# Second edge pass of a four-layer graph network: the products as 64x64 tiles, four at a time

**Profile.** One profiled execution on the slowest core, in us unless ns is written; L12 is line 12 of the kernel. 1 busy time (PEld: TensorE's weight loads), 2 busy tenths in 40 slices (PEclk: granted clock), 3 DMA queues, 4 the chain that ended last, 5 costly groups with the idle time before them and its releaser, 6 DMA issues. The chain is left out here.

```text
span 4328.3 us, 65784 instructions
## 1 busy us (share of the span) xinstructions
PE 3344.0 (77%) x20105; PEld 1485.8 (34%) x20105; DVE 3769.3 (87%) x6296; ACT 2147.9 (50%) x4398; POOL 1865.8 (43%) x3682
## 2 busy tenths in 40 slices
PE   5665555566499999999982999999999995177176
PEld 2111111212144444444431444444444442122122
DVE  8999999899788888888888888888888886898898
ACT  6999987576243434444432444444444442075076
POOL 0100555000577777777751666666666665000000
PEclk9989888677699999999995999999999997589589
DMA  4763999765255555555540333333333332545544
GB/s 162 303 261 146 330 354 359 237 203 184 84 143 151 142 140 143 150 143 142 142 113 17 92 92 92 93 92 94 92 92 93 93 93 66 209 178 193 185 169 179
DMA packets 373210, 675.88 MB, mean 156 GB/s; under 512 B 74685, under 2 KB 274941, under 8 KB 361217
## 3 DMA queue, kind: packets, MB, share of 16 engines
q1 hardware_dynamic: 297392, 559.11, 39.3%
q0 software_dynamic: 39568, 78.78, 6.7%
q10 hardware_dynamic: 35904, 33.79, 2.6%
HBM read 399.80 MB, written 271.65 MB: 155 GB/s over the span
## 5 line engine op out<-in xcount | busy, mean ns | idle before, releaser
L735 POOL DMA_INDIRECT arena<-h_table,srci x808 | 784.6, 971 | 302.1 <-issue 204.4
L830 PE MATMUL banks<-arena 128*128 128x500 bf16 x1440 | 421.3, 425 | 285.6 <-DVE arena L1482 229.9
L1773 DVE TENSOR_TENSOR arena<-banks,arena 128x1024 f32<-128x1024 f32 x404 | 493.7, 1222 | 63.3 <-PE banks L934 56.0
L1886 DVE TENSOR_TENSOR arena<-banks,arena 128x512 f32<-128x512 f32 x808 | 518.6, 684 | 32.3 <-PE banks L1037 8.7
L1894 DVE TENSOR_TENSOR arena<-banks,arena 128x512 f32<-128x512 f32 x808 | 517.0, 681 | 1.3 <-PE banks L1043 1.3
L1167 ACT ACTIVATE arena<-arena,h 128x128 bf16<-128x128 f16 x1440 | 454.6, 387 | 81.9 <-DVEq L1398 41.0
L1326 ACT ACTIVATE arena<-banks 64x256 f32<-64x256 f32 x808 | 305.2, 378 | 337.7 <-PE banks L1069 330.7
L1057 PE MATMUL banks<-arena 128*64 128x256 f32 x3232 | 438.5, 392 | 0.5 <-DVE arena L1896 0.5
L1043 PE MATMUL banks<-arena 64*128 64x512 f32 x1616 | 436.3, 618 | 0.9 <-DVE arena L1894 0.9
L940 PE MATMUL banks<-arena 128*64 128x256 f32 x3232 | 427.4, 385 | 0.0
L1470 DVE TENSOR_SCALAR arena<-arena,agg 128x500 bf16<-128x500 f16 x1440 | 416.5, 367 | 0.2 <-DVE h L1462 0.2
(11 more groups left out here) (302 smaller groups left out, 6387.2 us busy)
## 6 DMA issues: line engine op xcount, KB each, us to landing
arena<-c_flat SPq DMA_DIRECT2D x75, 1562.5 KB, 6.8
slots<-arena SPq DMA_DIRECT2D x90, 1000.0 KB, 4.3
arena<-hs_dump SPq DMA_DIRECT2D x404, 128.0 KB
arena<-mask_rows SPq DMA_DIRECT2D x50, 781.2 KB, 4.2
arena<-in_edge_attr SPq DMA_DIRECT2D x202, 128.0 KB
arena<-placed SPq DMA_DIRECT2D x202, 128.0 KB
xs_dump<-arena SPq DMA_DIRECT2D x202, 128.0 KB
hs_dump<-arena SPq DMA_DIRECT2D x202, 128.0 KB
```

The lines of the kernel that those rows point to most:

```text
L735: pool.indirect_dma_start(out=xs[par][:, k * D:(k + 1) * D], out_offset=None, in_=h_table, in_offset=bass.IndirectOffsetOnAxis(ap=srci[:, ...
L830: last = pe.matmul(ps[4 + r % 2][:, 0:BW], row_hot[r][:, k * P:(k + 1) * P], col_hot[r][:, k * BW:(k + 1) * BW], start=k == 0, stop=k == K ...
L1773: V.tensor_tensor(bt_pair[i].rearrange("p (j n) -> p j n", j=2), banks[:, 5 * COLS:7 * COLS].rearrange("p (j n) -> p j n", j=2), h2k[t % 2 ...
L1886: V.tensor_tensor(dt_[j % 2], ps[3 + j % 2][:, :], xat[t % 3], ALU.mult).then_inc(dt_sb, 1)
```

**Timings so far.**

| | us |
|---|---|
| time, median of 3 runs (4331.6 to 4335.09) | 4333.0 |
| span of the profiled execution | 4328.3 |
| TensorE matmuls busy (PE) | 3344.0 |
| TensorE weight loads busy (PEld) | 1485.8 |
| VectorE busy (DVE) | 3769.3 |
| ScalarE busy (ACT) | 2147.9 |
| GpSimd busy (POOL) | 1865.8 |

**Reference program.**

```python
def f(W1, W2, W3):
    tp = (x_src[:, :, None] * edge_sh[:, None, :]).reshape(n_edges, d * s)   # d = 64, s = 8
    out1 = jnp.concatenate([x_src, tp], axis=-1)
    out2 = _mlp(edge_inv, W1, W2, W3)
    return out1 * out2
...
edge_v = f(Wv1, Wv2, Wv3)
edge_v = edge_v.reshape(n_edges, H, F // H) * jnp.sqrt(jax.nn.relu(alpha))[:, :, None]
edge_v = edge_v.reshape(n_edges, F)                                          # F = 64 * 9
node_out = jax.ops.segment_sum(edge_v, edge_dst, num_segments=n_nodes)
return node_out @ W_out
```

**Modification.** The 8 components are no longer stacked on the partitions two by two with 512 edges along the columns. The two halves of the 512 edges lie on the two halves of the partitions, with 256 edges along the columns, and each component has its own 64 partitions for each half. Basis, value, own and message are each issued as 64x64 tiles, one for each pair of a row half and a column half of TensorE's array; value and basis tiles take 256 columns, own and message tiles 128. The matmul instructions of a turn go from 42 to 134. PSUM banks: basis 0 and 1, value 2 and 3, message 4 and 5, own and the turns 6 and 7. VectorE multiplies 1024 columns out of two banks in one instruction, ScalarE copies a turned tile in one instruction, `W_out` is loaded after the first pass. Basis and value of a turn now follow its turning by one iteration of TensorE's loop and not by two. The diff, cut to its core:

```diff
         v3 = [c1(P) for _ in range(5)]
-        wo = [c1(D) for _ in range(6)]
+        wo = [c1(D) for _ in range(S + 1)]
...
-        xat = [c3(TW) for _ in range(3)]
-        x0t = [c3(TW // 2) for _ in range(3)]
+        xt = [c3(TW) for _ in range(3)]
+        xat, x0t = [v[:, 0:TW // 2] for v in xt], [v[:, TW // 2:TW] for v in xt]
         sht2 = [c3(TW, BF16) for _ in range(2)]
-        dt_ = [c3(TW) for _ in range(2)]
-        vt = [*(c3(TW) for _ in range(4)), c3(TW // 2)]
+        dt_ = [c3(2 * TW) for _ in range(2)]
+        vt = [*(c3(2 * TW) for _ in range(2)), c3(TW // 2)]
...
             barrier(sp, 2)
+            wout_v = wout[D:D * 9, :].rearrange("(d s) o -> s d o", s=S)
+            for r in range(2):
+                rows = slice(r * D, (r + 1) * D)
+                for s_ in range(S):
+                    sp.dma_start(wo[s_][rows, :], wout_v[s_]).then_inc(wo_in, 16)
+                sp.dma_start(wo[S][rows, :], wout[0:D, :]).then_inc(wo_in, 16)
             sp.wait_ge(setup_p, 2)
...
                     summing.do(pool.tensor_tensor(carried, before, same_prev[:, t * K + c:t * K + c + 1].to_broadcast([P, D]), ALU.mult))
-                    step = pool.tensor_tensor(run[par][:, c * D:(c + 1) * D], carried, msgr[:, c * D:(c + 1) * D], ALU.add)
+                    at_ = (c % 2 * 2 + c // 2) * D
+                    step = pool.tensor_tensor(run[par][:, c * D:(c + 1) * D], carried, msgr[:, at_:at_ + D], ALU.add)
                     if c < K - 1:
...
-            def p2_basis(t, j):
-
-                at(dt_sb, t * 4 if j < 2 else t * 4 + 2, pe)
-                rows = slice(D * (j % 2), D * (j % 2 + 1))
-                pe.matmul(ps[3 + j % 2][:, :], sel[rows, j, :], sht2[t % 2][rows, :], start=True, stop=True).then_inc(tv_ps, 1)
-
-            def p2_value(t, j):
-
-                at(vt_sb, t * 5 - 1 if j < 2 else t * 5 + 2, pe)
-                rows = slice(j % 2 * D, (j % 2 + 1) * D)
-                pe.matmul(ps[5 + j % 2][:, :], v3[j][rows, :], hv[t % 2][rows, :], start=True, stop=True).then_inc(y_ps, 1)
+            tiles = [(q, r) for q in range(2) for r in range(2)]
+
+            def rows_of(q):
+                return slice(q * D, (q + 1) * D)
+
+            def p2_basis(t, h):
+
+                at(dt_sb, t * 2 + h, pe)
+                for i in range(2):
+                    for q, r in tiles:
+                        last = pe.matmul(ps[q][rows_of(r), i * (TW // 2):(i + 1) * (TW // 2)], sel[rows_of(q), 2 * h + i, rows_of(q)],
+                                         sht2[t % 2][rows_of(q), r * (TW // 2):(r + 1) * (TW // 2)], start=True, stop=True)
+                last.then_inc(tv_ps, 1)
+
+            def p2_value(t, h):
+
+                at(vt_sb, t * 3 + h, pe)
+                for i in range(2):
+                    for q, r in tiles:
+                        last = pe.matmul(ps[2 + q][rows_of(r), i * (TW // 2):(i + 1) * (TW // 2)], v3[2 * h + i][rows_of(q), rows_of(q)],
+                                         hv[t % 2][rows_of(q), r * (TW // 2):(r + 1) * (TW // 2)], start=True, stop=True)
+                last.then_inc(y_ps, 1)
 
             def p2_own(t):
 
-                at(vt_sb, t * 5, pe)
-                for half in range(2):
-                    last = pe.matmul(ps[1][half * D:(half + 1) * D, 0:TW // 2], v3[4][:, 0:D],
-                                     hv[t % 2][:, half * (TW // 2):(half + 1) * (TW // 2)], start=True, stop=True)
-                last.then_inc(y_ps, 1)
-
-            def p2_message(j):
-
-                for k in range(2):
-                    if j < 4:
-                        last = pe.matmul(ps[2][k * D:(k + 1) * D, 0:TW // 2], wo[j], vt[j][:, k * (TW // 2):(k + 1) * (TW // 2)], start=j == 0, stop=False)
-                    else:
-                        last = pe.matmul(ps[2][k * D:(k + 1) * D, 0:TW // 2], wo[4 + k], vt[4], start=False, stop=True)
+                at(msgr_sb, t - 1, pe)
+                pe.wait_ge(xat_sb, t + 1)
+                for q, r in tiles:
+                    cols = r * (TW // 2) + q * P
+                    last = pe.matmul(ps[6 + q][rows_of(r), 0:P], v3[4][rows_of(q), 0:D], hv[t % 2][rows_of(q), cols:cols + P], start=True, stop=True)
+                last.then_inc(own_ps, 1)
+
+            def p2_message(h):
+
+                for n in range(4):
+                    s_ = 4 * h + n
+                    slot = (s_ % 2 * 2 + s_ % 4 // 2) * (TW // 2)
+                    for r, c in tiles:
+                        last = pe.matmul(ps[4 + r][rows_of(c), 0:P], wo[s_][rows_of(r), :], vt[h][rows_of(r), slot + c * P:slot + (c + 1) * P],
+                                         start=s_ == 0, stop=False)
                 return last
 
+            def p2_message_own():
+
+                for r, c in tiles:
+                    last = pe.matmul(ps[4 + r][rows_of(c), 0:P], wo[S][rows_of(r), :], vt[2][rows_of(r), c * P:(c + 1) * P], start=False, stop=True)
+                return last
+
             def p2_turned(t):
 
                 pe.wait_ge(xa_sb, t + 1)
-                at(xat_sb, t * 2, pe)
+                at(vt_sb, t * 3 - 1, pe)
                 for g in range(2):
-                    pe.transpose(ps[0][:, (2 + g) * P:(3 + g) * P], x0[t % 2][:, g * P:(g + 1) * P], ident)
+                    pe.transpose(ps[7][:, (2 + g) * P:(3 + g) * P], x0[t % 2][:, g * P:(g + 1) * P], ident)
                 for g in range(2):
-                    last = pe.transpose(ps[0][:, g * P:(g + 1) * P], xa[t % 2][:, g * P:(g + 1) * P], ident)
+                    last = pe.transpose(ps[7][:, g * P:(g + 1) * P], xa[t % 2][:, g * P:(g + 1) * P], ident)
                 last.then_inc(xa_ps, 1)
 
             def p2_back(t):
 
                 pe.wait_ge(msg_sb, t + 1)
+                pe.wait_ge(vt_sb, min(t + 1, T - 1) * 3 + 2)
                 at(msgr_sb, t, pe)
-                for g in range(2):
-                    last = pe.transpose(ps[7][:, g * P:(g + 1) * P], msgt[:, g * P:(g + 1) * P], ident)
+                for r in range(2):
+                    last = pe.transpose(ps[6][:, r * P:(r + 1) * P], msgt[:, r * P:(r + 1) * P], ident)
                 last.then_inc(msgx_ps, 1)
 
-            for t in range(-1, T + 2):
-                if 0 <= t - 1 < T:
-                    pe.wait_ge(hidden_in[(t - 1) % 2], ((t - 1) // 2 + 1) * 64)
-                    for j in (0, 1):
-                        p2_basis(t - 1, j)
-                    for j in (0, 1):
-                        p2_value(t - 1, j)
-                if 0 <= t - 2:
-                    pe.wait_ge(vt_sb, t * 5 - 5)
-                    p2_message(2)
-                    p2_message(3)
-                    p2_message(4).then_inc(msg_ps, 1)
-                if 0 <= t - 1 < T:
-                    for j in (2, 3):
-                        p2_basis(t - 1, j)
-                    for j in (2, 3):
-                        p2_value(t - 1, j)
+            pe.wait_ge(wo_in, 16 * 2 * (S + 1))
+            for t in range(-1, T + 1):
+                if 0 <= t < T:
+                    pe.wait_ge(hidden_in[t % 2], (t // 2 + 1) * 64)
+                    p2_basis(t, 0)
+                    p2_value(t, 0)
+                    p2_own(t)
+                if 0 <= t - 1:
+                    pe.wait_ge(vt_sb, t * 3)
+                    p2_message(1)
+                    p2_message_own().then_inc(msg_ps, 1)
+                if 0 <= t < T:
+                    p2_basis(t, 1)
+                    p2_value(t, 1)
                 if t + 1 < T:
                     p2_turned(t + 1)
-                if 0 <= t - 2:
-                    p2_back(t - 2)
-                if 0 <= t - 1 < T:
-                    at(msg_sb, t - 1, pe)
-                    pe.wait_ge(vt_sb, t * 5 - 3)
-                    p2_message(0)
-                    p2_message(1).then_inc(half_ps, 1)
-                    p2_own(t - 1)
+                if 0 <= t - 1:
+                    p2_back(t - 1)
+                if 0 <= t < T:
+                    at(msg_sb, t, pe)
+                    pe.wait_ge(vt_sb, t * 3 + 1)
+                    p2_message(0).then_inc(half_ps, 1)
             barrier(pe, 4)
...
                 at(msgx_ps, t, act)
-                act.activation(msgt, ps[2][:, 0:TW // 2], ACT.Copy).then_inc(msg_sb, 1)
+                act.activation(msgt.rearrange("p (r n) -> p r n", r=2), banks[:, 4 * COLS:6 * COLS].rearrange("p (r n) -> p r n", r=2)[:, :, 0:P],
+                               ACT.Copy).then_inc(msg_sb, 1)
 
             def p2_turned(t, r):
 
                 act.wait_ge(xa_ps, t + 1)
-                at(dt_sb, t * 4 - 8, act)
-                for half in range(2):
-                    for k in range(2):
-                        copied = act.activation(xat[r][half * D:(half + 1) * D, k * (TW // 2):(k + 1) * (TW // 2)],
-                                                ps[0][k * D:(k + 1) * D, 0:TW // 2], ACT.Copy)
-                copied.then_inc(xat_sb, 1)
-                at(vt_sb, t * 5 - 10, act)
```

(81 more changed lines are left out.)

**Forecast.** The prediction took TensorE to bound the second edge pass: 6.29 - 0.46 - 0.28 = 5.55 us a turn, 202 x 0.74 = 150 us less than 4333.0, so 4183 us, 8 times in 10 between 4115 and 4350.

**Effect.** Faster: a run takes 2.5% less time than it did.

The changed kernel takes 4223.4 us (median of 4 runs, 4218.8 to 4228.0) against 4332.3 us before: a ratio of 0.9751, 95% interval 0.9739 to 0.9763, so 109 us less. The prediction of 4183 us had the direction, with a gain of 150 us.

A forecast was written before the change was run, and what follows sets the result against it.

The forecast's parts named there:

- TensorE sets the pace: Second edge pass: TensorE, busy 200.00 us in 200, sets the turn of 6.29 us, VectorE close behind at 168.04.
- Halving the own product and its message saves 0.46 us: TensorE's own products and their message ran against zeros in half the rows; halving both groups of four saves 0.46 us.
- The engines still overlap: Basis (0.2 us of streaming) fits under VectorE's value pass, value (0.9 us) under its basis pass, despite banks no longer doubled.
- VectorE's busy time falls to 4.7 us a turn: Four VectorE passes of 1222 ns replace eight of 684 ns: 0.58 us less, about 4.7 of 5.28 us a turn.
- Fewer changes of tile shape: On TensorE, about six shape changes a turn before, after only around the turns: four gaps of 0.07 us go.
- The rival, 134 small matmuls too slow to issue: 134 TensorE matmuls at 50 ns each make a turn 6.7 us plus 0.3 of gaps, 4475 us; slower had 0.23.

**Why the prediction was right in direction and 40 us too low.**

**The main cause of the gain: a shorter ring.** Before, a turn of 6.30 us was a ring: value product, turns, first message half and own product on TensorE, then own pass, two basis passes and two value passes on VectorE, whose end frees the bank for the next value product. (A ring is a chain of instructions, here over both engines, in which each waits for the one ahead until the chain comes back to itself.) The changed kernel's ring is 5.79 us. The change issues the own product right behind the first-half value product and puts VectorE's own pass ahead of the second half, so both leave the ring, and a first-half basis product takes their place. On TensorE 0.65 us of own product became 0.44 of basis, and 0.34 us of own pass fell out. With this reorder alone, in the kernel before, with its tiles and passes, the time fell by 53 us (ratio 0.9873), where TensorE's work of 6.04 us a turn stopped it. With only the own part's columns halved, product and message (the kernel then leaves the own part out of its output), it fell by 45 us (0.9899). With both it fell by 94 us (0.9777), at a turn of 5.84 us, of the 109 us that the change gave (0.9751), without a 64x64 tile, a wide pass or ScalarE's single copy. Some 3 us of the rest are a shorter wait at the start of the pass. The other 0.05 us a turn are not shown by a run: by the traces they fit a change of tile shape that left the ring (about 0.10 us) and a value product that is 0.04 us shorter, less what VectorE's longer steps cost (0.07).

**"TensorE sets the pace": this step failed.** It was read from 200.00 us busy of 200, but ends of matmuls are modelled, and that row hid two things: a wait of 0.27 us a turn for VectorE, which shows in the weight loads, and 0.88 us in which VectorE waited for the own product. With the own part's columns halved in the kernel before, 0.43 us of streaming went and only 0.22 us a turn came back. With only the order changed, TensorE's work as it was, 53 us came back. The prediction puts the whole gain down to less work of TensorE and gives the own product's new place no weight, though that alone is worth about half. That its sum still came within 40 us is in part luck.

**"Halving the own product and its message saves 0.46 us": right as work, not as time.** Eight small own-message instructions take 0.22 us where four of the old took 0.53. After the change TensorE's work has slack all the same: with the own product issued three times over in the changed kernel, 0.43 us of work more, the time rose by 30 us, not 87. Most of those 30 us (0.11 us a turn, 22 us) stand in a second ring, of 5.90 us, in which VectorE's own pass waits for the own message product.

**"The engines still overlap": this is where the 40 us went.** The predicted turn was 5.55 us, the measured one 5.79. Basis and value products were thought to fit under VectorE's passes by their length. They do by length, but not by place: the next turn's first basis stands behind the message half, and VectorE waits 0.47 us a turn for it. When that one basis product was moved ahead of the message half, the changed kernel took 4175.6 us, at 5.46 to 5.6 us a turn. That is 7 us under the prediction, whose 5.55 us for TensorE's work was thus close; the step that failed is that the turn would be as short as that work.

**"VectorE's busy time falls to 4.7 us a turn": mis-sized.** It is 5.1 us (177.64 us in 34.5 turns), from 5.28. Eight passes of 684 ns were never eight times 684: in the kernel before, two in a row took 1.28 us together, and the next pair started 1.20 us after the first. A wide pass is 1218 to 1225 ns, and the one that reads what it wrote starts 1.32 us after it (2804.08 to 2805.40 in the changed kernel), where one that doesn't starts 1.14 us after it (2805.40 to 2806.54). So the two steps in the ring grew from 2.53 to 2.60 us, and the wide passes were no source of the gain.

**"Fewer changes of tile shape": right in kind.** With small tiles the own message follows on the message half and the basis on that at 0.22 us for each group of eight, without the 0.07 us seen before, and groups around the turns keep their gap: sixteen value instructions take 1.02 us to the turns and 0.86 to a product of their own shape. The prediction counted six changes of shape a turn and four gaps gone; in the order of the products it is five before and two after, so three gaps of 0.07 us. The Trainium skill, TensorEngine Tiling (Array Packing), section Key Properties, says that a change of tiling mode drains TensorE. The traces agree in that a gap of 0.07 to 0.16 us stands at such a change.

**The rival, 134 small matmuls too slow to issue: it didn't come.** Thirty-two message instructions with their loads take 0.92 us, 29 ns each, the same as eight of twice the area and twice the columns took before. That is a burst; over a long stretch, in the changed kernel with the early basis, 4902 matmul instructions of all kinds went in 200 us, 41 ns each, where the rival took 50 ns. By the same page of the Trainium skill, section Instruction Overhead, a matmul has an overhead of about 60 cycles on trn2, by an estimate at 2.4 GHz 25 ns; the 29 ns lie above that, so the trace doesn't contradict it.

**What to carry to other kernels.**

Before costing a change by the work it removes from the busiest engine, follow one turn of the loop by starts through both engines until it comes back to itself. Only what stands in that ring is worth its length, and only down to what one engine's own work takes (6.04 us a turn here with the order alone changed). A product whose result nobody needs soon should be issued where the ring waits, not inside it. Then look at what takes its place: here a 0.2 us product behind a 0.92 us one cost 48 us, and moving it ahead got them back. Two narrow passes that alternate between buffers can beat one wide pass when the next instruction reads what the wide one wrote (1.20 us against 1.32 here).

**What the runs showed of the hardware.**

64x64 tiles, four at once, each with its own weight load, ran at 29 ns a matmul instruction of 128 columns and at 54 ns of 256 columns (16 in 0.86 us, 2803.86 to 2804.72), with no loss against tiles of twice the area. Where TensorE hardly ever waited for another engine, something else came up. In the changed kernel with the early basis and the own product three times over, rows of TensorE waited on "issue" (up to 0.8 us), and 0.43 us of work cost 0.49 (98 us over 202 turns), though a turn without such waits took 5.90 us, as much as the work adds up to. With the early basis alone such waits reached 1.1 us, in some stretches and not in others (5.47 us a turn in one, 5.62 in another). What they are was not settled.
